# Routing two of four token chunks inside the attention turns of a vision block

## The diff under test

- The attention turns are no longer a loop: all of them stand in one list with the routing stages. Projection, norm, logits, choosing, scaling, transposing and admitting of chunks 0 and 1 stand behind turns 6 to 17; of chunk 2, the projection, the norm and the logits. Chunks 2 and 3 are routed behind the last turn, in a new order.
- ScalarE writes the queries twice, each time masked to one parity of heads, where GpSimd masked them in every turn (`qdiag`). GpSimd no longer copies the tokens for the values (`xpair`); TensorE reads them in place. Score tiles have 98 partitions instead of 128, and the transposes 98 columns.
- GpSimd instead of VectorE writes the chosen mask (`is_equal`).
- PSUM banks of the centred sums, the logits and the transposed gates differ, with other waits.
- SyncE loads the first gates of a chunk right after it stored them, not after the next chunk's store.
- The first two expert pairs of TensorE's loop are written out, with `start_sum(3)` in the first.

The diff, cut to its core:

```diff
-        x0 = sb("x0", [P, CH, CW])
+        qbuf = sb("qbuf", [P, CH, 2, CW])
+        x0, xenh = qbuf[:, :, 0, :], qbuf[:, :, 1, :]
...
-        qbias = sb("qbias", [P, 1])
-        qT = xenh
...
-        probsT = sb("probsT", [PW, 2, HP * P])
+        smax = sb("smax", [PW, 2, HEADS])
+        sshift = sb("sshift", [PW, 2, CW])
+        probs = sb("probs", [PW, 2, HP, 2, SEQ])
+        ssum = sb("ssum", [PW, 2, HEADS])
+        rsum = sb("rsum", [PW, 2, HEADS])
+        probsT = sb("probsT", [PW, 2, HP * PW])
...
-        b_cen, b_v, b_s, b_pT, b_o, b_proj = bank[0], bank[1], bank[2:4], bank[4], bank[5:7], bank[7]
+        b_v, b_s, b_pT, b_o, b_proj = bank[1], bank[2:4], bank[4], bank[5:7], bank[7]
+        b_cen = (bank[0], bank[0], bank[0], bank[6])
         b_var = b_proj
 
-        b_logits, b_gT = (b_s[0], b_v, b_v, b_v), b_o
+        b_logits, b_gT = (bank[0], bank[0], bank[1], bank[6]), (bank[7], bank[0], bank[5], bank[7])
...
-        FIRST = TILES + 1
-        LOOPS = CH - 2
-
-
-        TAIL = (("attend", 13), ("upper", 0), ("fetch", 15), ("attend", 14), ("upper", 1), ("project", 2), ("attend", 15),
-                ("variance", 2), ("logits", 0), ("attend", 16), ("norm", 2), ("upper", 2), ("attend", 17), ("choose", 0),
-                ("gate_up", 0), ("attend", 18), ("project", 3), ("centre", 3), ("choose", 1), ("scale", 0), ("logits", 2),
-                ("variance", 3), ("sum", 0), ("gates", 0), ("scale", 1), ("norm", 3), ("upper", 3), ("gates", 1), ("logits", 3),
-                ("choose", 2), ("admit", 0), ("choose", 3), ("gate_up", 1), ("scale", 2), ("scale", 3), ("hidden", 0), ("gates", 2),
-                ("admit", 1), ("hidden", 1), ("gates", 3), ("gate_up", 2), ("admit", 2), ("hidden", 2), ("gate_up", 3), ("admit", 3),
-                ("sum", 3), ("sum", 1), ("sum", 2), ("hidden", 3))
-
-        def tail(stages):
-            for name, c in TAIL:
+        TURNS = [("fetch", 2), ("normalise", 0)]
+        BEHIND = {6: [("project", 0)], 7: [("variance", 0)], 8: [("norm", 0)], 9: [("upper", 0), ("logits", 0)],
+                  10: [("project", 1), ("choose", 0), ("lower", 0)], 11: [("variance", 1), ("select", 0), ("scale", 0)],
+                  12: [("norm", 1), ("share", 0)], 13: [("gates", 0), ("upper", 1), ("logits", 1), ("admit", 0)],
+                  14: [("project", 2), ("choose", 1), ("lower", 1)], 15: [("variance", 2), ("select", 1), ("scale", 1)],
+                  16: [("norm", 2), ("share", 1), ("upper", 2), ("gate_up", 0)],
+                  17: [("gates", 1), ("admit", 1), ("lower", 2)], 18: [("logits", 2)]}
+        for n in range(2, PAIRS + 3):
+            TURNS += [("fetch", n + 1), ("attend", n), ("normalise", n - 1)] + BEHIND.get(n, [])
+        TURNS += [("choose", 2), ("project", 3), ("select", 2), ("gate_up", 1), ("centre", 3), ("scale", 2), ("share", 2), ("variance", 3),
+                  ("sum", 0), ("gates", 2), ("norm", 3), ("upper", 3), ("lower", 3), ("admit", 2), ("logits", 3), ("sum", 1), ("choose", 3),
+                  ("select", 3), ("scale", 3), ("share", 3), ("hidden", 0), ("gate_up", 2), ("gates", 3), ("hidden", 1),
+                  ("admit", 3), ("gate_up", 3), ("sum", 2), ("hidden", 2), ("hidden", 3)]
+
+        def turns(stages):
+            for name, c in TURNS:
                 if name in stages:
                     stages[name](c)
...
-            store_gates(0)
-            for c in range(1, CH):
+            for c in range(CH):
                 store_gates(c)
-                load_first_gates(c - 1)
-            load_first_gates(CH - 1)
+                load_first_gates(c)
...
-            def scores(j, s, n):
-                pe.wait_ge(qdiag_ready, j + 1)
+                pe.matmul(b_v[0:PW, 0:P], xn[:, j * PW:(j + 1) * PW], w(W_V, P), start=True, stop=True).then_inc(v_mm, 1)
+
+            def scores(j, s):
                 pe.wait_ge(khead_ready, j + 1)
-                if n >= 2:
+                pe.wait_ge(q_ready, j // TILES + 1)
+                if j >= 2:
                     pe.wait_ge(sshift_ready, j - 1)
-                pe.matmul(b_s[s][:, 0:CW], bandq[:, :], bandk[:, :], start=True, stop=False)
+                pe.matmul(b_s[s][0:PW, 0:CW], bandq[:, :, :].rearrange("p a b -> p (a b)"), bandk[:, :], start=True, stop=False)
                 for m in range(2):
-                    last = pe.matmul(b_s[s][:, 0:CW].rearrange("p (h m k) -> p h m k", h=HP, m=2)[:, :, m, :],
-                                     qdiag[:, s, m, :, :].rearrange("p a b -> p (a b)"), khead[:, s, m, :, :], start=False, stop=(m == 1))
+                    last = pe.matmul(b_s[s][0:PW, 0:CW].rearrange("p (h m k) -> p h m k", h=HP, m=2)[:, :, m, :],
+                                     qhead[:, 2 * j + m, :, :].rearrange("p a b -> p (a b)"), khead[:, s, m, :, :], start=False, stop=(m == 1))
                 last.then_inc(scores_mm, 1)
...
-            def attend(j, n, between=None):
-
+            def attend(n):
+                if n == 0:
+                    pe.wait_ge(band_ready, 2)
+                elif n == 1:
+                    pe.wait_ge(q_ready, 2)
+                    pe.wait_ge(k_ready, 1)
+                elif n <= 4:
+                    pe.wait_ge(q_ready, n)
+                    pe.wait_ge(k_ready, n)
                 if n < PAIRS:
-                    scores(j, n % 2, n)
+                    scores(n, n % 2)
                 if n >= 3:
-                    weigh_values(j - 3, (n - 1) % 2, n - 3)
+                    weigh_values(n - 3, (n - 1) % 2)
                 if 2 <= n <= PAIRS + 1:
-                    transpose_probs(j - 2, n % 2, n - 2)
-                if between:
-                    between()
+                    transpose_probs(n - 2, n % 2)
+                if n % TILES == 3 and n > TILES and n < PAIRS:
+                    centre_out(n // TILES - 1)
                 if 1 <= n <= PAIRS:
-                    project_v(j - 1, (n - 1) % 2, n - 1)
+                    project_v(n - 1, (n - 1) % 2)
...
-            with pe.Fori(0, LOOPS) as r:
-                for u in range(TILES):
-                    attend(TILES * r + (FIRST + u), FIRST + u, (lambda: centre_out(r)) if u == 2 else None)
-                    if u == 1:
-                        project_out(r)
-                    if u == 2:
-                        variance_out(r)
+            start(stages, attend=attend)
...
                 if c == 0:
-                    act.wait_ge(qbias_ready, 1)
+                    act.wait_ge(qbias_ready, 2)
                 act.wait_ge(qk_mm, c + 1)
-                act.activation(qT[:, c, :], bA[c][:, 0:CW], ACT.Identity, bias=qbias[:, :], scale=1.0 / HD ** 0.5).then_inc(q_ready, 1)
+                for t in range(2):
+                    last = act.activation(qhead[:, CI * c:CI * (c + 1), t, :], bA[c][:, 0:CW].rearrange("p (a b) -> p a b", a=CI), ACT.Identity, bias=qbias[:, t:t + 1], scale=qscale[:, t:t + 1])
+                last.then_inc(q_ready, 1)
...
                 last.then_inc(marked_ready, 1)
-                dve.wait_ge(marked_ready, c + 1)
-                dve.tensor_tensor(gsel[:, c, :, 0:E], logits[:, c, :, 0:E], marked[:, c, :, 0:E], ALU.not_equal).then_inc(chosen_ready, 1)
...
-            def fetch_tokens(j, s, n):
-
-                if n >= 2:
-                    pool.wait_ge(v_mm, j - 1)
-                pool.tensor_copy(xpair[:, s, :], xn[:, bass.ds(j * PW, PW)]).then_inc(xpair_ready, 1)
-
-            def fetch_q(j, s, n):
-
-                if n >= 2:
+            def fetch(j):
+                if j >= PAIRS:
+                    return
+                if j == 0:
+                    pool.wait_ge(s_consts, 16)
+                pool.wait_ge(k_ready, j // TILES + 1)
+                if j >= 2:
                     pool.wait_ge(scores_mm, j - 1)
-                q = qflat[:, bass.ds(j * PW, PW)].rearrange("p (a b) -> p a b", a=2)
-                pool.tensor_tensor(qdiag[:, s, :, :, 0:SEQ], bcast(q, 2, 2), bcast(bcast(c_(C_PARITY, 2), 1, 2), 3, SEQ),
-                                   ALU.mult).then_inc(qdiag_ready, 1)
-
-            def fetch_k(j, s, n):
-
-                k = kflat[:, bass.ds(j * PW, PW)].rearrange("p (a b) -> p a b", a=2)
-                pool.tensor_tensor(khead[:, s, :, :, :], bcast(k, 2, HP), bcast(bcast(c_(C_HP, HP), 1, 2), 3, SEQ),
+                k = kflat[:, j * PW:(j + 1) * PW].rearrange("p (a b) -> p a b", a=2)
+                pool.tensor_tensor(khead[:, j % 2, :, :, :], bcast(k, 2, HP), bcast(bcast(c_(C_HP, HP), 1, 2), 3, SEQ),
                                    ALU.mult).then_inc(khead_ready, 1)
 
-            def fetch(j, n):
-                fetch_q(j, n % 2, n)
-                fetch_k(j, n % 2, n)
-                fetch_tokens(j, n % 2, n)
-
-            def first_fetch(n):
-                if n == 0:
-                    pool.wait_ge(s_consts, 16)
-                    pool.wait_ge(pads_ready, 1)
-                    pool.wait_ge(q_ready, 1)
```

(169 more changed lines are left out.)

99 lines of the change are left out of this document (41 added, 58 removed).

## The program it belongs to

```python
h = tok_ref(x, ...)                      # patches @ W, spinor term, layer norm, W_out
h = h + attn_ref(layernorm(h), ...)
h = h + ffn_ref(layernorm(h), ...)
...
# attn_ref
q = q + ocr_bias.reshape(H, hd)
scores = einsum('bqhd,bkhd->bhqk', q, k) / sqrt(hd)
scores = scores + band_mask              # 0.1 where |i - j| <= 5
out = einsum('bhqk,bkhd->bqhd', softmax(scores), v).reshape(B, S, D)
return out @ Wo.T + bo
...
# ffn_ref
router_probs = softmax(x @ router_w.T + bias)
topk_p, topk_i = top_k(router_probs, 6)
topk_p = topk_p / (sum(topk_p) + 1e-09)
slot = pos - group_starts                # place of a token in its expert's queue, in token order
valid = slot < C
expert_out = down(silu(gate(x_e)) * up(x_e))     # for each expert e
return mean(shared experts) + sum of topk_p * expert_out over valid slots
```

## Baseline

| what | value |
|---|---|
| time, median of 3 runs | 361.72 us (361.3 to 362.65) |
| the profiled execution's own time | 362.77 us |
| its span in the trace | 360.9 us |
| TensorE busy | 330.2 us (91%) |
| VectorE busy | 237.1 us (66%) |
| ScalarE busy | 207.9 us (58%) |
| GpSimd busy | 265.1 us (73%) |
| mean granted clock of TensorE | 0.975 |

### One profiled run, no edit

One profiled execution on the slowest core, in us unless ns is written; L12 is line 12 of the kernel. 1 busy time (PEld: TensorE's weight loads), 2 busy tenths in 40 slices (PEclk: granted clock), 3 DMA queues, 4 the chain that ended last, 5 costly groups with the idle time before them and its releaser, 6 DMA issues.

```text
span 360.9 us, 7182 instructions
## 1 busy us (share of the span) xinstructions
PE 330.2 (91%) x1862; PEld 276.4 (77%) x1862; DVE 237.1 (66%) x472; ACT 207.9 (58%) x488; POOL 265.1 (73%) x296
## 2 busy tenths in 40 slices
PE   3999888888888759999999999999999999999994
PEld 2543345666656448889999999999999999999992
DVE  0122769767865897766677667766766676677665
ACT  1115873866765444656666656765666566656662
POOL 2000328998763445799999999999999999999992
PEclk9999999999999858999999999999999999999997
DMA  8930000010000004896464665674656746646202
GB/s 300 382 92 0 2 0 0 2 46 0 2 0 2 0 12 135 201 232 158 140 184 121 151 173 124 162 166 133 171 139 143 182 118 171 161 121 166 68 0 89
DMA packets 15580, 40.11 MB, mean 111 GB/s; under 512 B 2128, under 2 KB 11344, under 8 KB 15568
## 3 DMA queue, kind: packets, MB, share of 16 engines
q1 hardware_dynamic: 15568, 39.97, 41.6%
HBM read 38.76 MB, written 1.20 MB: 111 GB/s over the span
## 4 chain that ended last, share of the span: by engine, by line
POOL 28%; PE 22%; issue 18%; DVE 13%; ACT 9%; SPq 3%; DMA 2%; POOLq 2%; ACTq 1%; DVEq 1%
POOL hid L1043 23%; PE bank L343 5%; DVE prod L902 5%; POOL wl L1001 4%; ACT act_g L720 4%; SPq L313 2%; PE bank L406 2%; PE bank L415 2%; PE bank L437 2%; ACT wh L628 2%; DMA pat<-patches 1%; PE bank L426 1%; PE bank L460 1%; PE bank L366 1%; PE bank L372 1%
## 5 line engine op out<-in xcount | busy, mean ns | idle before, releaser
L1043 POOL TENSOR_TENSOR hid<-prod,pat 128x392 f32<-128x392 f32 x128 | 145.8, 1158 | 14.3 <-DVE prod L902 13.0
L908 DVE TENSOR_TENSOR hidl<-hid,hidh 128x392 fp32r<-128x392 f32 x132 | 92.6, 702 | 63.9 <-ACT hidh L726 63.9
L726 ACT ACTIVATE hidh<-hid 128x392 fp32r<-128x392 f32 x132 | 69.6, 527 | 69.2 <-POOL hid L1043 69.1
L519 PE MATMUL bank<-x2h,wh 128*128 128x392 f32 x264 | 94.0, 356 | 0.7 <-ACT logits L704 0.5
L521 PE MATMUL bank<-x2h,wl 128*128 128x392 f32 x264 | 91.1, 345 | 0.0
L520 PE MATMUL bank<-x2l,wh 128*128 128x392 f32 x264 | 90.8, 344 | 0.0
L902 DVE TENSOR_TENSOR prod<-bank,act_g 128x392 f32<-128x392 f32 x132 | 73.5, 557 | 2.6 <-ACT act_g L720 2.4
L720 ACT ACTIVATE act_g<-bank 128x392 f32<-128x392 f32 x132 | 64.6, 489 | 14.9 <-PE bank L521 12.6
L519 PEld LDWEIGHTS bank<-x2h,wh 128*128 128x128 f32 x264 | 50.3, 191 | 5.3 <-issue 0.9
L520 PEld LDWEIGHTS bank<-x2l,wh 128*128 128x128 f32 x264 | 50.5, 191 | 0.0
L521 PEld LDWEIGHTS bank<-x2h,wl 128*128 128x128 f32 x264 | 50.3, 190 | 0.0
(11 more groups left out here) (125 smaller groups left out, 408.9 us busy)
## 6 DMA issues: line engine op xcount, KB each, us to landing
pat<-gate_scratch SPq DMA_DIRECT2D x60, 392.0 KB, 5.2
wraw<-experts SPq DMA_DIRECT2D x33, 192.0 KB, 2.4
pat<-patches SPq DMA_DIRECT2D x3, 1176.0 KB, 12.5
pat<-gate_scratch SPq DMA_DIRECT2D x16, 98.0 KB, 2.8
pat<-patches SPq DMA_DIRECT2D x2, 588.0 KB, 4.8
out<-xman SPq DMA_DIRECT2D x4, 196.0 KB, 2.1
wts<-weights SPq DMA_DIRECT2D x1, 691.0 KB, 6.6
cst<-consts SPq DMA_DIRECT2D x1, 520.5 KB, 7.4
```

The source lines that it names most:

```text
L519: pe.matmul(b[:, 0:CW], wh[:, hs, a:a + P], x2h[:, c, :], start=True, stop=False)
L726: act.activation(hidh[:, c, :], hid[:, c % 2, :], ACT.Copy).then_inc(hidh_ready, 1)
L908: dve.tensor_tensor(hidl[:, c, :], hid[:, c % 2, :], hidh[:, c, :].bitcast(F32), ALU.subtract).then_inc(hidl_ready, 1)
L1043: pool.tensor_tensor(hid[:, c % 2, :], prod[:, c % 2, :], gate, ALU.mult).then_inc(hid_ready, 1)
```

## Timing with the edit

Change in run time: +3.6%.

The changed kernel took 375.01 us (median of 4 runs, 374.11 to 376.59) against 362.19: a ratio of 1.0361 (95% interval 1.032 to 1.0402), slower by 12.8 us.

What follows compares the result with a forecast made beforehand. It took TensorE (12.23 of 14 us) as fullest in attention and VectorE (11.23 of 12) as the routing stage's limit, with the expert loop's work unchanged. Terms: -4.5 - 3.5 + 4 - 1.5 = -5.5 us, giving 356.2 us, range 350.0 to 361.0.

Steps and rivals of the forecast that it cites:

- Choosing chunk 2 and admitting chunk 0 leave the path: minus 4.5 us: Routing stage after attention: chunk 2's top-8 search and an admission no longer precede chunk 3's search on VectorE, saving 4.5 us.
- The first routed product follows without waiting for its gates: minus 3.5 us: Expert loop's start on GpSimd: routed products follow the shared ones without a gate-transfer wait; 3.5 of some 7 idle us return.
- 4 us lengthen attention: Attention turns: routing two chunks adds some 10 us of VectorE work; about 6 fit its idle time, 4 us lengthen attention.
- Issue gaps, queries and transposes: minus 1.5 us: Attention loop: its 0.79 us issue gaps go, two on the path, saving 1.5 us; second query write and narrower transposes roughly cancel.
- The way to the other side: Attention turns: choosing stalls VectorE's shift and sums, chunk 2's attention ends 10 us later, only 8 return: 364 us; slower 0.10.

## Looking back

### Why the prediction was wrong

The forecast was 356.2 us, by 5.5 us faster; the kernel took 375.0, by 12.8 us slower. The main cause is the order of the stages in the list that every engine walks. With that order put back (and the PSUM banks, waits and gate transfers that go with it) and the rest of the change kept, the kernel took 358.2 us. The order costs 16.8 us, the rest of the change saves 4.0. Much of the 16.8 is the fall of TensorE's granted clock. Idle products show this: products that nothing reads, put where TensorE waits, hold the clock up:

| part | us | worked out from |
|---|---|---|
| four splits of the expert weights on GpSimd, now ahead of turn 2 | +6.4 | 375.01 - 368.64, the splits alone put back |
| routing of chunks 0 and 1 in the turns and the new tail: lower clock | +7.4 | 368.64 - 361.25, idle products added to that |
| the same: waits and load at the full clock | +3.0 | 361.25 - 358.23, to the old order |
| written-out turns, masked queries, narrower tiles, fewer copies, mask on GpSimd | -4.0 | 358.23 - 362.2 |

The intervals of these times reach about 1 us to either side, so the line of 3.0 us is the least certain. Of the first line about 2 us may be the clock too: with idle products also ahead of turn 2, and the splits left where the change put them, the kernel took 365.5 us, 4.3 more than with idle products and the splits put back. In all the lower clock makes about 9.5 of the 16.8 us (375.01 - 365.53). The idle products may themselves delay a little, so the waits may be smaller than the 7.3 us left for them.

Point by point:

- **A term that was missing: the splits.** The prediction counted the written-out list of turns only as a gain of issue gaps. It did not ask which untouched code now stands ahead of it. GpSimd's four splits of the expert weights stood behind its turn 6, and now stand ahead of turn 2: TensorE waited 6.04 us, and the clock fell to 0.50 until about 71 us. GpSimd worked its list off in order: `khead`, the masked keys that TensorE waited for, started at 65.68 us, behind a split that ended at 65.73 (spans on GpSimd are rough). The Trainium skill (PSUM — Partial Sum Buffer, "Engine vs sequencer instructions") says that the queues of ScalarE, VectorE and GpSimd are strict FIFO; the trace agrees. With the splits alone put back the kernel took 368.6 us.
- **"Choosing chunk 2 and admitting chunk 0 leave the path: minus 4.5 us": failed.** Both stood on VectorE between the last norm and the choice of chunk 3. From the start of the last projection to the first shared product it took 18.2 us before (115.18 to 133.4) and 17.9 after (127.09 to 145.0). They hid the logits of chunk 3 (2.71 us at the lower clock, and 0.40 to copy) that lie just beneath; only 1.3 us of the 4.5 fell away between norm and choice. From the choice to the product it became 5.3 us instead of 4.8, with the mask on GpSimd (0.86 us) in the chain, and the stretch from projection to norm 0.4 us longer. In both orders the first shared product stands behind the scaling of chunk 3, so taking other chunks' work away ahead of it freed only 0.3 us. With the clock held by idle products, and the splits put back, the same way took 16.7 us.
- **"The first routed product follows without waiting for its gates: minus 3.5 us": mis-sized from the start.** The prediction took the landing of a transfer at 147.0 us for the start of that product. Before the change it started at 143.5 us, after a wait for VectorE; only the fourth routed product waited for a transfer, for 1.28 us, so about that much was to be had. After the change no gate transfer was waited for. But TensorE had so little work left in this stretch (1.82 of 6 us from 138 to 144 us) that it ran the shared experts at 0.50 until about 157 us, and the way from the first shared to the first routed product grew from 10.1 to 12.3 us. With idle products that held the clock it was 9.1.
- **"4 us lengthen attention": mis-sized.** From the projection of chunk 0 to that of chunk 3 it took 40.8 us before, 48.1 after; with the other parts of the change alike, 46.9 with the new order (splits put back) and 37.6 with the old one, 9.3 more. With the clock held by idle products it was 44.5, so 2.4 of the 9.3 are the clock and 6.9 are waits and load. The prediction set an estimated 10 us of VectorE's work against VectorE's idle time and let 6 of them fit; little of it fitted, though after the change VectorE was busy for only 9.27 of 14 us from 88 to 102 us (10.75 before). In the turns its idle time was waiting for the other engines, not room. Moving the routing stages a turn on took VectorE's wait for GpSimd's chosen exponentials from 4.2 to 0.8 us and this way to 43.8 us, but only 1.4 us, within the noise, came off the whole time. How the 6.9 us split between load, wrong neighbours in the list, and the other banks and waits stays open.
- **What was left of the two gains.** With the clock held, and the splits put back, it takes 25.9 us from the last projection to the first routed product; the old order takes 27.9 (27.5 with idle products). So of the 8 us that these two terms took off, some 2 come. The 6.9 us of longer turns less these 2 make 4.9; about 1.2 more are gained behind the first routed product, and the rest of the way to the net +3.0 in the table is within the scatter of the runs.
- **"Issue gaps, queries and transposes: minus 1.5 us": right in sign, too small.** All these parts together save 4.0 us; which part saves how much was not tried, but 3.2 of it lie between the projections of chunks 0 and 3 (37.6 us against 40.8).
- **The way to the other side** that the prediction named (choosing stalls the turns' own steps, 364 us) was right in kind, as the longer turns show; it lacked the splits and the clock.

### What to carry to other kernels

When straight code becomes one list, compare each engine's whole order with the old one: a stage that no line of the diff touches can end up ahead of what the next engine waits for. Work taken from a bottleneck is worth only the distance to the next chain beneath it, here 0.3 us of 4.5; and idle time inside these pipelined turns was not room for other work. Where TensorE is thinned out, read the granted clock of the stretch and ask whether TensorE is on the path there; idle products held the clock in these runs, and showed that its fall had cost 7.4 us in one order and nothing in the other.

### What the runs showed of the hardware

The fall of the clock cost 7.4 us in one order and nothing measurable in the other. In the old order the mean granted clock of 0.975 over 356.1 us means some 18 us at 1.2 GHz (356.1 x 0.025 x 2, an estimate); held at 1.00, the kernel took 358.29 instead of 358.23 us: behind the last norm VectorE's own work (3.1 us) was as long as the slow logits (3.2 us), and the gate transfers followed either way. In the new order with the splits put back, 0.955 over 366.5 us means some 33 us (an estimate), and holding the clock gave 7.4. The Trainium skill (TensorE: Matmul & The Clock Gate, "Terms") puts the penalty at about the throttled time times the share of the clock that is lost, which would be an estimated 9 and 16.5 us here; both measurements lie well below, and the measurements decide. For the old order the chain shows why (other work of the same length stood beside the slow products); for the new one that part of them was off the path is argued, not shown.
